# Gate rows of a mixture-of-experts stage: a spreading product on TensorE against broadcast reads from memory

## The edit

The gates are no longer split in three parts. They are turned once in float32, written to a tensor in memory (`gates_d`, 8 rows of 1,024), and read back for every gated step as rows that all partitions of an expert share, into a ring of four tiles; `hidden` multiplies by such a tile. The spreading product and its constant are gone. The shared chunks come first and skip `hidden`: `product` writes their hidden rows itself. The next gate and up products wait for the readers of their banks one by one, and the positions of many stages in the list are set anew.

```diff
+CHUNK = list(range(E * FE // P, NCH)) + list(range(E * FE // P))
+FNC = [FN[c] for c in CHUNK]
+NSHARED = NCH - E * FE // P
+GRING = 4
+GATED = [n for n, (c, h) in enumerate(STEP) if c >= NSHARED]
+def gated_before(n):
+    return sum(1 for k in GATED if k < n)
+def gate_rows(c):
+    f0 = CHUNK[c] * P
+    edges = [f0] + [e * FE for e in range(1, E) if f0 < e * FE < f0 + P] + [f0 + P]
+    return [(a // FE, a - f0, z - f0) for a, z in zip(edges, edges[1:])]
...
 FFN = [
-    (0.153, "gate_up", 0, 0), (1.416, "gate_up", 0, 1), (2.626, "SILU", 0, 0), (2.93, "spread", 0, 0),
-    (3.14, "PROD", 0, 0), (4.885, "HID", 0, 0), (5.724, "HID_LO", 0, 0), (6.427, "HID_HI", 0, 0),
+    (-9.046, "GATE_IN", 0, 0), (0.153, "gate_up", 0, 0), (1.416, "gate_up", 0, 1), (2.626, "SILU", 0, 0),
+    (3.14, "PROD", 0, 0), (4.885, "HID", 0, 0), (5.243, "HID_LO", 0, 0), (6.96, "HID_HI", 0, 0),
     (8.599, "down", 0, 0),
...
-        gatew = sb("gatew", [P, TC, NW])
-        rest_g = sb("rest_g", [P, TC, NW])
-        part_g = sb("part_g", [P, TC, 3, NW], BF16)
-        gateT = sb("gateT", [3 * NW, B * T], BF16)
+        gatew = sb("gatew", [P, TC, E])
+        gateT = sb("gateT", [E, B * T])
+        gates_d = nc.dram_tensor("gates_d", (E, B * T), F32).ap()
...
+        G = [sb(f"G{i}", [P, HALF]) for i in range(GRING)]
...
-                    load(w_in[:, c % 2], w_ffn[c + 2], ld_w[c % 2])
+                    load(w_in[:, c % 2], w_ffn[CHUNK[c + 2]], ld_w[c % 2])
+            def gates_out(b):
+                sp.wait_ge(gateT_done, b + 1)
+                sp.dma_start(gates_d[:, b * T:(b + 1) * T], gateT[:, b * T:(b + 1) * T]).then_inc(gate_out[b], 16)
+            def gates_in(n):
+                c, half = STEP[n]
+                if c < NSHARED:
+                    return
+                i = gated_before(n)
+                if i == 0:
+                    sp.wait_ge(pv_done, 2 * B)
+                if i >= GRING:
+                    sp.wait_ge(hid_done, i - GRING + 1)
+                for b in range(2 * half, 2 * half + 2):
+                    sp.wait_ge(gate_out[b], 16)
+                for e, r0, r1 in gate_rows(c):
+                    row = gates_d[e:e + 1, half * HALF:(half + 1) * HALF]
+                    sp.dma_start(G[i % GRING][r0:r1, :], row.to_broadcast([r1 - r0, HALF])).then_inc(ld_g[i % GRING], 16)
...
             def turn_gate(b, u):
-                    last = pe.transpose(M0b[0:3 * NW, q * P:(q + 1) * P],
-                                        part_g[:, q, :, :].rearrange("p a e -> p (a e)"), identb[:])
+                    last = pe.transpose(M0[0:E, q * P:(q + 1) * P], gatew[:, q, :], ident[:])
...
             def gate_up(n, j):
-                    if n >= 2:
-                        pe.wait_ge(hid_done, n - 1)
+                if n >= 2:
+                    pe.wait_ge((silu_done, prod_done)[j], n - 1)
...
-            def spread(n, u):
-                pe.wait_ge(silu_done, n + 1)
-                pe.matmul(GU[n][0][0:fn, :], sel[:, c * P:c * P + fn],
-                          gateT[:, half * HALF:(half + 1) * HALF], start=True, stop=True).then_inc(spread_done, 1)
...
             def gates(b, u):
-                step(ve.scalar_tensor_tensor(gatew[:, :, 0:E], rank[:], 2.0, score[:], ALU.is_lt, ALU.mult))
-                settle()
                 if b >= 1:
                     v.wait_ge(gT_done, b)
-                    v.wait_ge(gparts_done, b)
-                step(ve.tensor_copy(part_g[:, :, 0, :], gatew[:]))
-                settle()
-                step(ve.tensor_tensor(rest_g[:], gatew[:], part_g[:, :, 0, :], ALU.subtract))
-                settle()
-                step(ve.tensor_copy(part_g[:, :, 1, :], rest_g[:]))
-                settle()
-                ve.tensor_tensor(part_g[:, :, 2, :], rest_g[:], part_g[:, :, 1, :], ALU.subtract).then_inc(gparts_done, 1)
+                ve.scalar_tensor_tensor(gatew[:], rank[:], 2.0, score[:], ALU.is_lt, ALU.mult).then_inc(gate_done, 1)
...
             def product(n, u):
+                dst = (hid if STEP[n][0] < NSHARED else gu)[n % 2]
+                ve.tensor_tensor(dst[0:fn, :], GU[n][1][0:fn, :], sg[n % 2][0:fn, :], ALU.mult).then_inc(prod_done, 1)
             def hidden(n, u):
+                if STEP[n][0] < NSHARED:
+                    return
-                v.wait_ge(spread_done, n + 1)
+                v.wait_ge(ld_g[i % GRING], 16 * gate_loads(n))
-                ve.tensor_tensor(hid[n % 2][0:fn, :], GU[n][0][0:fn, :], gu[n % 2][0:fn, :], ALU.mult).then_inc(hid_done, 1)
+                ve.tensor_tensor(hid[n % 2][0:fn, :], G[i % GRING][0:fn, :], gu[n % 2][0:fn, :], ALU.mult).then_inc(hid_done, 1)
```

More of the change, by code:

```diff
@@ L103, with gate_loads @@
 STEPS = len(STEP)
-MX = [
[8 rows of a table removed]
+CHUNK = list(range(E * FE // P, NCH)) + list(range(E * FE // P))
[9 more added lines that the diff above has]
+    return [(a // FE, a - f0, z - f0) for a, z in zip(edges, edges[1:])]
+def gate_loads(n):
+    return sum(len(gate_rows(STEP[k][0])) for k in GATED if k <= n and (gated_before(k) - gated_before(n)) % GRING == 0)
@@ L124 @@
+MX = [
[8 rows of a table added]
 ]
 START = [
[L126 to L130, removed]
@@ L131 @@
-    (517.293, "fold", 3, 0),
+    (8.291, "proj", 0, 0), (8.791, "turn_v", 0, 0), (32.492, "PROJ", 0, 0), (33.706, "TURN_V", 0, 0),
+    (33.934, "proj", 1, 0), (48.837, "BY_HALF", 0, 0), (48.993, "PROJ", 1, 0), (64.569, "ROUTE", 0, 0),
+    (76.677, "MAX_PARTS", 0, 0), (88.705, "route", 0, 0), (97.836, "MAX_PARTS", 0, 1), (103.018, "route", 0, 1),
+    (106.802, "ROUTE", 0, 1), (243.822, "ROWS_LG", 0, 0), (296.116, "fold", 0, 0), (333.464, "ROWS_LG", 1, 0),
+    (348.982, "fold", 1, 0), (507.798, "ROWS_LG", 2, 0), (510.144, "fold", 2, 0), (516.673, "ROWS_LG", 3, 0),
@@ L132 @@
+    (517.153, "fold", 3, 0),
 ]
 BODY_0 = [
[L134 to L138, removed]
@@ L139 @@
-    (72.988, "BY_HALF", 2, 0),
+    (-14.138, "BY_HALF", 1, 0), (12.412, "XA_QK", 0, 0), (12.542, "xa_qk", 0, 0), (13.328, "times_v", 0, 0),
+    (14.88, "xa_energy", 0, 0), (15.321, "XA_ENERGY", 0, 0), (16.939, "times_v", 0, 1), (17.189, "MAX_PARTS", 1, 0),
+    (17.525, "ROUTE", 1, 0), (18.605, "route", 1, 0), (18.693, "times_v", 0, 2), (18.843, "XA_SCALE", 0, 0),
+    (19.234, "TURN_V", 1, 0), (19.499, "turn_v", 1, 0), (19.673, "XA_FLIP", 0, 0), (19.875, "xa_flip", 0, 0),
+    (21.366, "PROJ", 2, 0), (21.376, "proj", 2, 0), (21.773, "TIMES_V", 0, 0), (48.526, "BY_HALF", 2, 0),
@@ L140 @@
+    (100.261, "WEIGHTS", 0, 0),
 ]
 BODY_1 = [
[L142 to L151, removed]
@@ L152 @@
-    (29.641, "flip_x2", -1, 0), (36.83, "BY_HALF", 2, 0), (38.728, "LOGITS", -1, 0), (40.261, "SCORES", -1, 0),
-    (40.939, "GATES", -1, 0), (68.451, "logits", -1, 0),
+    (-42.357, "times_v", -1, 3), (-5.589, "TURN", -1, 0), (0.666, "turn", -1, 0), (2.081, "TIMES_V", -1, 1),
+    (2.461, "times_v", -1, 4), (2.474, "times_v", -1, 5), (5.298, "turn", -1, 1), (5.95, "TURN", -1, 1),
+    (7.395, "FLIP_Y", -1, 0), (8.229, "flip_y", -1, 0), (8.524, "TURN_GATE", -2, 0), (9.79, "NORM1", -1, 0),
+    (9.967, "wo", -1, 0), (10.14, "xa_qk", 0, 0), (10.467, "NORM1", -1, 1), (11.823, "XA_QK", 0, 0),
@@ new lines @@
+    (12.292, "times_v", 0, 0), (12.972, "times_v", 0, 1), (13, "xa_energy", 0, 0), (14.14, "XA_ENERGY", 0, 0),
+    (14.704, "flip_x1", -1, 0), (16.006, "XA_SCALE", 0, 0), (16.104, "times_v", 0, 2), (16.376, "FLIP_X1", -1, 0),
+    (17.196, "turn_gate", -2, 0), (19.537, "xa_flip", 0, 0), (20.121, "XA_FLIP", 0, 0), (20.256, "xm", -1, 0),
+    (20.375, "route", 1, 0), (20.438, "TIMES_V", 0, 0), (20.51, "MAX_PARTS", 1, 0), (20.522, "ROUTE", 1, 0),
+    (20.564, "NORM2", -1, 0), (20.677, "TURN_V", 1, 0), (20.98, "turn_v", 1, 0), (21.182, "NORM2", -1, 1),
@@ L154 @@
+    (21.445, "PROJ", 2, 0), (21.61, "proj", 2, 0), (23.064, "WEIGHTS", 0, 0), (23.19, "FLIP_X2", -1, 0),
+    (34.622, "BY_HALF", 2, 0), (44.62, "LOGITS", -1, 0), (46.919, "flip_x2", -1, 0), (48.233, "SCORES", -1, 0),
+    (65.017, "logits", -1, 0), (101.316, "GATES", -1, 0), (251.483, "GATE_OUT", -2, 0),
 ]
 BODY_2 = [
-    (-77.252, "times_v", -1, 3), (-44.377, "times_v", -1, 4), (1.059, "turn", -1, 0), (1.156, "times_v", -1, 5),
-    (2.375, "TIMES_V", -1, 1), (3.399, "TURN", -1, 0), (5.566, "TURN_GATE", -2, 0), (5.803, "TURN", -1, 1),
@@ L158 @@
[L158 to L167, removed]
+    (-64.055, "times_v", -1, 3), (-41.197, "times_v", -1, 4), (0.696, "turn", -1, 0), (1.95, "TURN", -1, 0),
@@ new lines @@
+    (2.5, "TIMES_V", -1, 1), (2.719, "times_v", -1, 5), (2.733, "TURN_GATE", -2, 0), (4.8, "turn_gate", -2, 0),
+    (4.888, "turn", -1, 1), (5.015, "TURN", -1, 1), (7.227, "flip_y", -1, 0), (8.295, "FLIP_Y", -1, 0),
+    (12.708, "wo", -1, 0), (14.002, "NORM1", -1, 0), (14.21, "times_v", 0, 0), (15.158, "NORM1", -1, 1),
+    (15.159, "XA_QK", 0, 0), (15.472, "xa_qk", 0, 0), (16.42, "times_v", 0, 1), (16.446, "xa_energy", 0, 0),
```

(125 more changed lines are left out.)

## The program it belongs to

```python
sg = silu(x @ Wsg.T);  su = x @ Wsu.T                 # shared, 352 wide
shared_out = (sg * su) @ Wsd.T
scores = softmax(x @ Wr.T)                            # 8 experts
w_full = scores where among the token's top 2, else 0 # (tokens, 8)
g = silu(einsum(x, Wg));  u = einsum(x, Wu)           # 8 experts, 176 wide each
routed_out = einsum(g * u, Wd) weighted by w_full
out = layernorm(x + routed_out + shared_out)
```

## The kernel as it stood

| | |
|---|---|
| time, median of 3 runs | 324.42 us (324.19 to 324.8) |
| the profiled execution: its own time, its span | 325.14 us, 323.2 us |
| granted TensorE clock, mean | 0.972 of full speed |
| TensorE busy in the span | 283.8 us (88%) |
| TensorE busy in 200 to 240 us, and in 240 to 280 us | 39.84 us, 40.00 us |
| VectorE, ScalarE, GpSimd busy in 240 to 280 us | 13.52, 9.36, 17.80 us |
| bytes that the DMA engines moved per second in 240 to 280 us | 21 GB/s |
| the spreading product (L788) | 28 times, from 176.1 to 310.6 us |

### Profiler output for the unedited kernel

The page is one execution under the profiler, slowest core; times in us unless marked ns, Lnnn a source line. Parts: engine busy times, 40 slices in busy tenths (PEclk is TensorE's granted clock), DMA queues, the critical chain, the costliest instruction groups (busy, mean ns, idle before and its releaser), DMA issues. The chain is left out here.

```text
span 323.2 us, 4513 instructions
## 1 busy us (share of the span) xinstructions
PE 283.8 (88%) x1568; PEld 184.7 (57%) x1570; DVE 193.7 (60%) x451; ACT 124.9 (39%) x239; POOL 116.6 (36%) x127
## 2 busy tenths in 40 slices
PE   8586599879987799789989989999999999999990
PEld 4432234437453354416348777878878878887870
DVE  5479589358988889763625885633334333232476
ACT  3100166755563644656763613522221221222220
POOL 6000043523324333353540443135765543322341
PEclk9799689999999999979999999999999999999997
DMA  5549200230002400010001011001223000000002
GB/s 145 158 131 312 53 3 0 67 112 2 0 0 66 122 0 2 1 54 4 0 0 51 10 39 51 1 2 49 58 90 97 0 2 1 0 2 0 1 32 97
DMA packets 11630, 14.68 MB, mean 45 GB/s; under 512 B 2125, under 2 KB 9021, under 8 KB 11480
## 3 DMA queue, kind: packets, MB, share of 16 engines
q1 hardware_dynamic: 10888, 13.74, 14.2%
q10 hardware_dynamic: 720, 0.66, 0.7%
HBM read 9.17 MB, written 1.05 MB: 32 GB/s over the span
## 5 line engine op out<-in xcount | busy, mean ns | idle before, releaser
L1261 POOL TENSOR_SCALAR_AFFINE_SELECT probs<-probs 128x512 f32<-128x512 f32 x64 | 40.6, 639 | 99.5 <-ACT probs L863 99.5
L863 ACT ACTIVATE probs<-bank 128x512 f32<-128x512 f32 x96 | 54.8, 599 | 42.4 <-PE bank L603 41.0
L1279 POOL TENSOR_TENSOR h_lo<-hid,h_hi 128x512 fp32r<-128x512 f32 (+1 forms) x28 | 36.3, 1295 | 64.6 <-ACT h_hi L815 64.6
L1003 DVE TENSOR_REDUCE negmax<-bank 128x2 f32<-128x384 f32 (+3 forms) x88 | 52.6, 639 | 9.7 <-PE bank L576 8.9
L925 ACT ACTIVATE sg<-bank 128x512 f32<-128x512 f32 (+1 forms) x28 | 16.7, 597 | 82.1 <-PE bank L773 82.1
L1203 DVE TENSOR_TENSOR gu<-bank,sg 128x512 f32<-128x512 f32 (+1 forms) x28 | 19.3, 690 | 45.3 <-PE bank L773 27.5
L603 PE MATMUL bank<-QT,KZ 128*128 128x512 bf16 x96 | 35.4, 407 | 5.0 <-DMA QT<-mrow 2.8
L773 PE MATMUL bank<-x2T_hi,w_hi 128*128 128x512 f32 (+1 forms) x112 | 38.1, 421 | 0.0
L773 PE MATMUL bank<-x2T_lo,w_hi 128*128 128x512 f32 (+1 forms) x112 | 35.1, 394 | 0.0
L773 PE MATMUL bank<-x2T_hi,w_lo 128*128 128x512 f32 (+1 forms) x112 | 35.0, 393 | 0.0
L576 PE MATMUL bank<-KZ,QT 128*128 128x128 bf16 (+3 forms) x128 | 32.3, 310 | 0.0
(11 more groups left out here) (123 smaller groups left out, 406.7 us busy)
## 6 DMA issues: line engine op xcount, KB each, us to landing
w_in<-w_ffn SPq DMA_DIRECT2D x14, 384.0 KB, 3.0
QT<-part_q SPq DMA_DIRECT2D x19, 128.0 KB, 2.4
xT_s<-x_T SPq DMA_DIRECT2D x4, 256.0 KB, 3.2
x_s<-x_tok SPq DMA_DIRECT2D x1, 1024.0 KB, 9.2
out<-x_s SPq DMA_DIRECT2D x4, 256.0 KB, 2.0
KD<-part_k SPq DMA_DIRECT2D x24, 32.0 KB, 1.9
QT<-part_q ACTq DMA_DIRECT2D x5, 128.0 KB
ctxT_s<-ctx_T SPq DMA_DIRECT2D x4, 128.0 KB, 3.1
```

What stands on the lines that cost most here:

```text
L863: nc.scalar.activation(probs[:, slot % RING, k, :], ST[n % 2][:, :], ACT.Exp, scale=SCALE).then_inc(exp_done, 1)
L1003: ve.tensor_reduce(negmax[:, i, :, p:p + per].rearrange("p a n -> p n a"), o, AX_X, ALU.max, negate=True).then_inc(max_done, 1)
L1261: gp.affine_select(out=t, in_=t, compare_op=ALU.is_ge, fill=0.0, base=0, pattern=[[0, REP], [1, P]], channel_multiplier=-1).then_inc(causa ...
L1279: gp.tensor_tensor(h_lo[n % 2][0:fn, :], hid[n % 2][0:fn, :], h_hi[n % 2][0:fn, :].bitcast(F32), ALU.subtract).then_inc(hlo_done, 1)
```

## On the chip

Run time went down by 3.1%.

The changed kernel took 314.03 us (median of 4 runs, 311.33 to 314.7) against 324.31 us (4 runs, 322.02 to 324.8). The ratio is 0.9687, with a 95% interval of 0.964 to 0.9734. The profiled execution took 313.89 us, its span is 312.2 us.

A forecast was written before the change was run, and what follows sets the result against it. The prediction took TensorE to bound the kernel from about 200 us on. Removing the spreading product gave 324.4 - 9.0 = 315.4 us, with the other terms cancelling or worth about nothing; range 313.2 to 317.6 us.

The forecast's parts named there:

- first term: On TensorE's queue in all 28 steps: removing the unhidden spreading product saves 28 times 0.32 us, 9.0 us.
- TensorE bounds the feed-forward, and nothing hides the product: From about 200 us on, the chain of waits holds only TensorE's products, 4.73 us a step.
- Idle time turned up and operations lost on VectorE "cancel": At 165 to 200 us, possible TensorE idle time against VectorE's four lost gate operations and six 0.69 us products: no net effect.
- The new order is "worth about nothing": Attention put in a new order: about nothing on average, with 1 to 2 us either way.
- The last step "loses a wait of 0.4 us": The last step's chain loses a wait of 0.4 us, counted as the share of its spreading product.
- Memory reads are hidden: In 22 gated steps, 256 KB gate tiles take some 2 us, asked for 13 us ahead, under half a 4.41 us step.
- slow case of 50 GB/s: Gate rows read at 50 GB/s: gated step 5.2 us, kernel about 333 us; slower by over 0.2% had chance 0.05.

## Looking back

### Why the prediction was right in the time and not in its parts

The main cause of the measured outcome is the spreading product's absence from TensorE's queue, 0.51 us in each of 28 steps. Left out alone from the kernel before, it took the time from 324.3 to 311.2 us; a product of the same shape put back in the changed kernel took it from 314.0 to 328.1 us (in its profile about 1.5 us of that are lost to a halved TensorE clock, an estimate from 3 us at a granted clock of 0.51). The prediction was 315.4 us and the kernel took 314.03 us, inside the range of 313.2 to 317.6 us. That it came so close is luck: its first term was 5.3 us too small, and against that stand 2.9 us that the first six steps did not give and 1.2 us lost at the end.

- **TensorE bounds the feed-forward, and nothing hides the product: right.** In mid feed-forward the chain of waits held nothing but TensorE's products in both kernels, and TensorE is busy for 40.00 of 40 us before and after.
- **"28 times 0.32 us, 9.0 us": mis-sized.** A step lost 0.51 us (4.73 to 4.22). A product with 27 rows of operands delays the weight load behind it: the next load starts 0.31 us after its own, where behind a product of all 128 rows it starts after 0.01 us. So the gate and up products behind it took 2.98 us instead of 2.79. The term is 28 times 0.51 us, 14.3 us. The row of the chain that carried the 0.32 us is a share of a queue, not the price of its removal. The Trainium skill ("TensorE: Matmul & The Clock Gate", section "LDWEIGHTS (loading the stationary operand)") has a weight load depend on its columns and not on its rows. For the load itself the trace agrees, 90 ns with 27 rows and 96 ns with 128; what differs is when the next one starts.
- **Idle time turned up and operations lost on VectorE "cancel": about so, in the old order.** The first six steps lie among the last batch's attention and norms, between the attention's end and the seventh step, and could give 3.1 us there. With the product alone left out this stretch went from 39.36 to 38.37 us: TensorE's busy time in it fell by 2.0 us (37.48 to 35.45) and its idle time rose by 1.0 us (1.88 to 2.92). With the rest of the change as well, but the old order, it went to 36.35 us, with 34.95 us busy and 1.40 us idle. So the product's absence alone did turn partly into idle time, and the other parts gave 2.0 us more. Which of them did (the shorter gates, the shared chunks first, the looser waits) is not shown, and each figure is from one trace.
- **The new order is "worth about nothing": failed, it costs.** With the whole order as before and everything else changed, the kernel took 309.6 us, ratio 0.958 (0.9527 to 0.9634) against 0.9687 (0.964 to 0.9734). The intervals just clear each other; by the ratios the old order is about 3.5 us better. Of that, 2.85 us are seen between the attention's end and the seventh step (36.35 for 39.20 us), all of it idle time of TensorE (1.40 for 4.28 us). It waits 2.6 us at once for the last normalisation there in the new order and 0.8 us in the old, and 1.7 us more for the third batch's router. Which of the moved stages costs them isn't settled. One was tried, a weight chunk's casts that now run beside the third batch's normalisation, which takes 3.15 us there and 0.74 us with GpSimd idle; moved back alone it gave 312.1 us, ratio 0.9662 (0.9598 to 0.9725), not told apart from no effect. In its profile 1.5 us were won and lost again to a halved TensorE clock behind the next wait: 1.1 us in 12 down products and 0.4 us in the four products ahead of them.
- **The last step "loses a wait of 0.4 us": failed.** The wait is gone (0.44 us of VectorE before the last `hidden`), but the end is no shorter. The stretch from the last step's first product to the end went from 16.97 to 17.62 us, where the missing product should have made it 0.5 us shorter. The queue is now short enough to run dry twice, 0.6 us each, before the high and the low part of the last step but one. The second wait has to do with the new gate tiles. Below are the chain's rows for that low part, first of the changed kernel, then of the kernel that only lacks the spreading product:

```profile
299.58 1.74 POOL h_lo L1307
295.00 1.30 POOL h_lo L1277
```

GpSimd's subtraction takes 1.74 us where VectorE multiplies by a gate tile beside it (from 299.48 us), and TensorE waits 0.59 us for it; it takes 1.30 us where the second factor lies in a bank, and the wait is 0.15 us. That is 0.44 us of the end.
- **Memory reads are hidden: right for the transfers.** A gate tile lands in 3.3 us, not the 2 us of the estimate, but is asked for 12.7 us ahead, and neither VectorE nor TensorE waited for one. The forecast's slow case of 50 GB/s, a figure for which the forecast had no row, was not met: 256 KB in 3.3 us is 79 GB/s. In the totals no cost of the reads and the shared chunks first shows: the kernel with the old order, reads and all, took 309.6 us, and the one without any read 311.2 us, with overlapping intervals. Only the 0.44 us above, of the gate's place in SBUF, show in a trace.

The account of the two profiled spans: 0.4 us in the attention, 0.2 us to the seventh step, 11.05 us in 21 steps, less 0.65 us at the end, 11.0 us in all.

### What to carry to other kernels

Price an instruction in a saturated TensorE queue by the period of the loop around it, and compare its neighbours' durations with those where it isn't there: a small product of few rows can cost its neighbours more than half of its own time again. Sum the gain by stretches: where TensorE works among another engine's chain, a shorter queue can turn into idle time; here 3.1 us of it gave 1.0 us until the rest of the change was in as well, and 0.2 us in the new order. When a change brings a new order with it, time the old order on the new instructions too; here it was 3.5 us better.

### What the runs showed of the hardware

- A product of 27 x 128 weights and 512 columns costs 0.51 us in a stream of full products whose pitch is 0.23 us; with 128 rows it costs 0.23 us, in bfloat16 and in float32 alike (the pitch is the time from one product's start to the next). Fewer rows made it dearer, not cheaper.
- VectorE's `hidden` product, and GpSimd's subtraction of the weights, slowed when the gate came from SBUF and not from PSUM, but only where the two ran at once. The page's groups (count | busy us, mean ns), two before the change and two after:

```profile
L1271 POOL TENSOR_TENSOR w_lo<-w_in,w_hi 128x768 fp32r<-128x768 f32 x14 | 25.7, 1839 | 15.2 <-DVE w_hi L1195 15.2
L1212 DVE TENSOR_TENSOR hid<-bank,gu 128x512 f32<-128x512 f32 (+1 forms) x28 | 19.3, 689 | 14.7 <-PE bank L788 13.2
L1299 POOL TENSOR_TENSOR w_lo<-w_in,w_hi 128x768 fp32r<-128x768 f32 x14 | 28.3, 2025 | 15.5 <-DVE w_hi L1216 15.5
L1240 DVE TENSOR_TENSOR hid<-G,gu 128x512 f32<-128x512 f32 x22 | 18.4, 836 | 0.6
```

The timeline of the changed kernel shows that the one which starts second pays:

```profile
240.47 0.68 DVE L1240 TENSOR_TENSOR hid<-G,gu 128x512 f32<-128x512 f32 x1
240.63 2.23 POOL L1299 TENSOR_TENSOR w_lo<-w_in,w_hi 128x768 fp32r<-128x768 f32 x1 [0.75 <-DVE w_hi L1216]
242.81 1.29 POOL L1307 TENSOR_TENSOR h_lo<-hid,h_hi 128x512 fp32r<-128x512 f32 x1
243.50 1.16 DVE L1240 TENSOR_TENSOR hid<-G,gu 128x512 f32<-128x512 f32 x1
```

The single `hid` operations with a gate tile run from 682 to 1346 ns. All eleven that start while GpSimd subtracts take 0.86 us or more, all eleven others 0.68 or 0.69 us. With the gate in a bank, beside the same GpSimd operations (the kernel before with only the spreading product left out), each took 0.68 or 0.69 us. The Trainium skill ("SBUF — State Buffer", section "Who interferes with whom") says that a VectorE instruction with two SBUF inputs contends with a GpSimd instruction that reads SBUF. The trace agrees, by these numbers. In the steady steps neither was on the path.
- The same section of the Trainium skill counts `tensor_scalar` among the operations that can contend with GpSimd, the later of the two being blocked. The trace agrees: the two normalising `tensor_scalar` took 0.74 us with GpSimd idle and 3.15 us beside its two subtractions.
- Two waits of TensorE of the same length, 2.59 and 2.60 us, at the same place in the program, were followed by different clocks: 1.00 of full speed in one kernel, 0.57 over the next 4 us in the other. One such wait cost 1.1 us in the 12 products behind it (2.56 for 1.43 us).
